# Nine places instead of seven for rows of ids, the tenth row issued ahead of the pairs' loads, in a DLRM tower

### What is the reference?

```python
# ids: (2048, 26) int32; 26 tables of 1000 to 125000 rows x 128; r_dense_x: (2048, 128)
e = jnp.stack([tbl_0[ids[:, 0]], ..., tbl_25[ids[:, 25]]], axis=1)          # (2048, 26, 128)
combined = jnp.concatenate([e, r_dense_x[:, None, :]], axis=1)               # 27 features
interact = jnp.einsum('bfd,bgd->bfg', combined, combined)
z = interact[:, triu_i, triu_j]                                              # 351 pairs
h = jnp.concatenate([z, r_dense_x], axis=1)                                  # (2048, 479)
h = jnp.maximum(h @ W_top1 + b_top1, 0.0)                                    # 512
h = jnp.maximum(h @ W_top2 + b_top2, 0.0)                                    # 256
y = h @ W_top3                                                               # (2048, 1)
```

### What was edited?

`SLOTS` becomes 9, so nine rows of the next unit are loaded ahead of the products' way through DRAM instead of seven. The one row that is left (the tenth) is issued behind the store of the products and before SyncE waits for that store, where before three rows were issued behind the fifteen loads of pairs. `h2` loses its own 2 KB per partition and is placed at the address of `z_h`; ScalarE's write of `z_h` therefore also waits for the `weighed` count of the unit before, VectorE's last read of `h2`.

```diff
@@
-    SLOTS = 7
+    SLOTS = 9
@@
-        h2 = sb("h2", [128, N2, UC], fp32)
+
+        h2 = nc.alloc_sbuf_tensor_at("h2", [128, N2, UC], fp32, offset=placed_at["z_h"])
@@ def products_through_dram(i)
                 store_products(sp, i, range(S // 2) if is_last(i) else range(S))
+                if not is_last(i):
+                    for o in range(SLOTS, NH):
+                        load_ids_row(i + 1, o)
                 sp.wait_ge(gram_stored, (i + 1) * S * 16)
                 reached(sp, l2_done, i * N2)
                 load_pairs(sp, i, slice(0, 3) if is_last(i) else slice(None))
@@ the loop over units on SyncE
                     load_dense(i + 1)
                 products_through_dram(i)
-                if not is_last(i):
-                    for o in range(SLOTS, NH):
-                        load_ids_row(i + 1, o)
                 if i > 0:
                     store_y(i - 1)
@@ later, on ScalarE
                     act.wait_ge(z_in[k], 16 * len(CHUNKS[k]) * (j + 1))
                     reached(act, l1_done, j * N1)
+                    reached(act, weighed, j)
                     nc.scalar.copy(z_h[:, k, :], z_raw[:, k, :]).then_inc(z_high, 1)
```

### What did one profiled run look like?

How to read it: one execution, slowest core, us unless ns; L and a number is a source line. 1 busy time by engine, 2 the same in 40 slices (tenths; PEclk the granted TensorE clock), 3 DMA queues, 4 the chain that set the end, 5 groups by cost and what they waited for, 6 DMA issues and landing times.

```text
span 417.0 us, 9831 instructions
## 1 busy us (share of the span) xinstructions
PE 341.8 (82%) x4178; PEld 324.6 (78%) x4178; DVE 248.9 (60%) x298; ACT 203.5 (49%) x273; POOL 253.0 (61%) x262
## 2 busy tenths in 40 slices
PE   0567679699995999699986999499994999599837
PEld 0566569598995989698986989399994989599736
DVE  3699488744675548754776558564585448662113
ACT  0565584346651385337553474336661475335612
POOL 4788877777777777777777577753777277000000
PEclk9999999889996999999996999889996999979959
DMA  6999525562446325762538225660446315500120
GB/s 175 249 243 255 139 71 149 121 127 52 129 108 132 92 60 150 128 124 53 143 94 138 73 67 149 113 125 23 114 119 123 81 47 146 68 5 2 38 75 0
DMA packets 38237, 44.80 MB, mean 107 GB/s; under 512 B 19561, under 2 KB 31473, under 8 KB 38194
## 3 DMA queue, kind: packets, MB, share of 16 engines
q1 hardware_dynamic: 28602, 24.32, 27.7%
q0 software_dynamic: 8192, 16.79, 16.5%
q10 hardware_dynamic: 1400, 3.07, 2.5%
HBM read 37.95 MB, written 6.20 MB: 106 GB/s over the span
## 4 chain that ended last, share of the span: by engine, by line
PE 50%; DVE 16%; DMA 13%; SPq 7%; issue 7%; ACT 4%; ACTq 3%; DVEq 0%
DVE hot L653 13%; PE ps_gram L434 13%; PE ps_mix L452 11%; PE ps_feat L416 7%; DMA ids_row<-in_ids_t 7%; PE ps_feat L417 7%; DMA products_dram<-gram 6%; SPq L302 6%; PE ps_feat L402 5%; PE ps_mix L485 3%; ACTq L289 2%; SPq L296 2%; PE ps_mix L490 1%; PE ps_feat L452 1%; ACT feat L564 1%
## 5 line engine op out<-in xcount | busy, mean ns | idle before, releaser
L378 POOL DMA_INDIRECT emb<-in_tbl,idx x256 | 252.4, 986 | 100.2 <-issue 76.2
L653 DVE TENSOR_TENSOR hot<-ids_row,ps_rows 125x1024 fp32r<-125x1024 int32 x160 | 186.6, 1215 | 59.6 <-DMA ids_row<-in_ids_t 30.4
L416 PE MATMUL ps_feat<-hot,held_h 125*128 125x256 f32 x640 | 166.4, 297 | 23.9 <-DVE held_l L639 20.1
L564 ACT COPY feat<-ps_feat 128x512 f32<-128x512 f32 x104 | 125.8, 1214 | 76.7 <-PE ps_feat L402 42.8
L417 PE MATMUL ps_feat<-hot,held_l 125*128 125x256 f32 x640 | 161.2, 289 | 0.0
L416 PEld LDWEIGHTS ps_feat<-hot,held_h 125*128 125x128 f32 x640 | 126.8, 198 | 25.9 <-issue 15.2
L417 PEld LDWEIGHTS ps_feat<-hot,held_l 125*128 125x128 f32 x640 | 126.5, 198 | 0.0
L434 PEld LDWEIGHTS ps_gram<-feat 128*54 128x54 f32 x2048 | 54.7, 130 | 11.2 <-ACT feat L564 5.7
L434 PE MATMUL ps_gram<-feat 128*54 128x54 f32 x2048 | 59.8, 215 | 2.5 <-ACT feat L564 2.3
L452 PE MATMUL ps_mix<-z_h,w1z_h 117*128 117x256 f32 x87 | 28.5, 327 | 34.6 <-DVE z_l L695 34.6
L585 ACT ACTIVATE h_h<-ps_mix,b_sb 128x256 fp32r<-128x256 f32 x29 | 13.8, 475 | 86.9 <-DVE h_x L701 86.9
(11 more groups left out here) (77 smaller groups left out, 248.3 us busy)
## 6 DMA issues: line engine op xcount, KB each, us to landing
ids_row<-in_ids_t SPq DMA_DIRECT2D x80, 128.0 KB, 7.1
products_dram<-gram SPq DMA_DIRECT2D x30, 189.0 KB
emb<-in_tbl,idx POOLq DMA_INDIRECT x256
z_raw<-products_dram SPq DMA_DIRECT2D x93, 26.0 KB
held_raw<-in_tbl ACTq DMA_DIRECT2D x5, 448.0 KB
held_raw<-in_tbl SPq DMA_DIRECT2D x5, 448.0 KB
dense<-in_dense_t SPq DMA_DIRECT2D x8, 128.0 KB
w1z_raw<-in_W_top SPq DMA_DIRECT2D x3, 234.0 KB
```

The costliest lines, as they stand in the source:

```text
L378: pool.indirect_dma_start(emb[:, h, f, :], None, table, bass.IndirectOffsetOnAxis(ap=idx[:, i * UNIT + h, f:f + 1].bitcast(u32), axis=0),) ...
L416: nc.tensor.matmul(dst, held_h[:, o, c, :], hot[:, n % 2, c, :], start=c == 0, stop=False)
L564: nc.scalar.copy(feat_v[:, f, b], src).then_inc(act_out, 1)
L653: nc.vector.tensor_tensor(hot[:, n % 2, chunks, :], bass.AP(ids_row, (n % SLOTS) * UC, [[SLOTS * UC, HR], [0, PC], [1, UC]]), row_nums[:, ...
```

### What were the times without the change?

| what | value |
| --- | --- |
| median of three runs | 418.01 us |
| the profiled execution | 419.08 us, its span 417.0 us |
| mean granted TensorE clock | 0.935 |
| TensorE matmuls busy | 341.8 us (82%) |
| VectorE busy | 248.9 us (60%) |
| ScalarE busy | 203.5 us (49%) |
| GpSimd busy | 253.0 us (61%), of this the gathers 252.4 us |
| ids_row loads | 80 of 128 KB, 7.1 us from issue to landing (median) |
| chain that ended last | PE 50%, DVE 16%, DMA 13%, SPq 7%, issue 7% |

### What happened to the run time?

Faster: a run takes 8.6% less time than it did.

The changed kernel takes 382.68 us (median of four runs, 382.23 to 383.28) against 418.75 us beside it: the ratio is 0.914 (95% interval 0.9094 to 0.9186), 36 us less. The profiled execution has a span of 380.4 us after 417.0, and a mean granted clock of 0.978 after 0.935.

What follows compares the result with a forecast made beforehand. It took TensorE to be held by VectorE, and VectorE by a row of ids. From 418 us it took off 26 us of idle time and 13 us of slow clock: 379 us, range 370 to 392.

Steps and rivals of the forecast that it cites:

- The idle time left in front of the low halves: TensorE's 34.6 us of waits for low halves in seven later units: about 1.2 us left per unit, 26 us saved.
- The clock: TensorE behind idle stretches in seven units: full clock instead of 0.62 over 5 us, 13 us saved; otherwise 392 us.
- The sum of 379 us: Whole kernel: 418 us less 26 us of idle time and 13 us of clock; nothing counted for unit 0.
- The way to end slower: Tenth row ahead of the pairs delays them 7.1 us; last low half about 2 us later per unit, near 430; slower 0.03.
- GpSimd as the next limit: GpSimd's gathers, 252.4 us plus 76.2 us of issue, 41 us against a 42 us unit; they run ahead, nothing counted.
- Layer 2's result on the address of the high halves: Layer 2's place on the high halves: its new wait is met a unit earlier, so it costs nothing.

### Why was the prediction right, and what it left out?

**The main cause.** The kernel went from 418.8 to 382.7 us because VectorE no longer waits, in each of the seven later units, for the row of ids at place 7. The waits for rows fell from 30.4 to 3.6 us, and TensorE's waits for the low halves of the pairs, which come behind that row's one-hot in VectorE's list, from 34.6 to 7.2 us. The seven units together became 41.4 us shorter (289.4 after 330.8, from the first to the last store of products): 27.4 us are TensorE's shorter waits, and 14.0 us are its clock: the same 3656 matmuls of these units kept TensorE busy for 280.9 us after 294.9.

**The idle time left in front of the low halves, forecast 1.2 us a unit and 26 us saved.** It was 1.0 us a unit and 27.4 us. The step held because it went by when each of three inputs of the low halves is ready: VectorE free of the five one-hots, the row there, the high half there. With the row early, the sixth one-hot's 2.3 us set the time, and the high halves were just in time.

**The clock, forecast 13 us.** TensorE's granted clock was 0.62 over the 5 us behind an idle stretch of 6.2 us, and 1.00 behind one of 1.0 us. With the wait kept but the idle time filled by 30 needless matmuls per unit (3.6 us) the kernel took 402.2 us against 419.5: the seven units were 18.4 us shorter, of which 4.6 are shorter waits for rows, so about 13.8 us are the clock's. In the changed kernel the matmuls of the seven units took 14.0 us less. The forecast rested on idle gaps of 1.2 us in the start-up that had left the clock full, and one such gap per unit did so here. The margin is small: with the tenth row's load put behind the loads of pairs, TensorE stood twice for 1.0 us within 3 us in one unit, and the clock was 0.50 in the next 3 us. The Trainium skill, "TensorE: Matmul & The Clock Gate", section "What's actually happening", says that the array's clock is halved by default and that activity releases it; the 0.62 and the 1.00 of these traces agree.

**The step that was missed: the start-up.** The sum of 379 us had nothing for unit 0, and gave no reason for it. There the change issues more rows early, in a stretch in which the DMA engines are already full (their share was 1.0 or more from 15 to 42 us before the change), and a gather issued at 47.8 us lands 11 us later; TensorE idles 6.2 us, the clock falls (means of 0.67 and 0.64 over two stretches of 5 us), and the first store of products comes 5.6 us later. With only seven rows of unit 1 loaded early, as before, that wait was 3.0 us, the first store came at 64.1 us instead of 68.1, and the kernel took 378.9 us, so the early rows are the cause of most of the loss. The first store came at 66.1 to 68.4 us in three executions with nine early rows in both units and at 62.4 to 63.6 in four with the old order. How the rows delay the gathers is argued only: the hardware queue's share of the DMA engines in 46 to 59 us was 49.8% against 12.6% before the change, but in one execution with the old order it was 41.6%, with a wait of 1.7 us. The Trainium skill, "DMA: Bandwidth & Descriptors", section "Issuing engines are not separate DMA queues", says that transfers from SyncE, ScalarE and GpSimd run on the same 16 DMA engines and interleave; the traces agree as far as they go, since GpSimd's gathers came late while SyncE's rows were moving. The forecast was 39 us of gain; 41.4 in the units and 0.8 behind the last store, less 5.6 in the start-up, give the 36.6 us between the two spans (36.1 between the medians).

**Which part of the change.** The prediction named both parts, the rows 7 and 8 loaded most of a unit ahead and the tenth row behind the store. The runs show that either suffices: with nine places and the tenth row behind the pairs the kernel took 383.2 us, with seven places and three rows between store and loads 382.5 us. The latter has no such loss in the start-up (first store at 63.2 us), but its seven units took 4.6 us more: 2.7 us in the first of them, where TensorE waited 2.0 us for a gathered row, and about 0.9 us in each of two in which the pairs came late.

**The way to end slower.** It was feared that a row ahead of the pairs in the queue holds them up by its time to landing, 7.1 us. One row did nothing of the kind: in the changed kernel TensorE's longest wait for a low half was 1.0 us. With three rows there, two units were about 0.9 us longer.

**GpSimd as the next limit.** The prediction saw GpSimd's gathers near and counted nothing for them, as they run ahead. They take 251.6 us and 77.1 us of issue, 41.1 us a unit, and a unit now takes 41.3 us. Behind unit 0 TensorE waited for no gather in the changed kernel, so there they did not bind. But GpSimd hardly rests any more: it waited 0.6 us in all for a free place where it had waited 20.5.

**Layer 2's result on the address of the high halves.** The prediction put nothing for the wait that this adds, and it showed in no row: ScalarE waited for the pairs alone before a high half, 12.1 us in all. This part was not run alone, so that it costs nothing is argued from the trace only.

### What carries over to other kernels?

When an engine's list is fixed, look at what stands behind a waiting instruction: here a row of 128 KB held up low halves that had all their inputs, and through them TensorE. Price an idle stretch of TensorE twice, once for its length and once for the slow clock behind it; filling the stretch with needless matmuls measures the second part by itself. And when a deeper ring moves loads ahead, look at the start-up too, where those loads meet a full set of DMA engines and delay something that is wanted sooner.

### What did the runs show of the hardware?

More TensorE work made the kernel faster: 210 added matmuls, some 25 us of busy time, put into idle stretches, cut 17 us (402.2 after 419.5 us).

TensorE's granted clock fell behind short idle stretches too. One of 6.2 us was followed by 5 us at a mean of 0.62, one of 2.0 us by 3.5 us at 0.63, and two of 1.0 us within 3 us by 3 us at 0.50; a single one of 1.0 us was followed by 1.00. The same 3656 matmuls took 294.9 us with seven waits of 3.4 to 6.2 us between them and 280.9 us with seven of 1.0.

When two more rows of ids (128 KB each) for each of the first two units were issued early, the first store of products came at 66.1 to 68.4 us instead of 62.4 to 63.6, and one gather took 11.0 us from issue to landing. The time that the rows' queue took from the DMA engines varied widely at the same order of loads: 12.6% with 0.41 MB in 13 us in one execution, 41.6% with 0.51 MB in another.
